# Inverse of the triangular matrices: Gauss steps on level matrices side by side, pairs in quarters

### What does this kernel compute?

```python
def step(S, inp):
    qt, kt, vt, gt, bt = inp
    S = S * jnp.exp(gt)[..., None]
    err = jnp.einsum('bhk,bhkv->bhv', kt, S)
    delta = bt[..., None] * (vt - err)
    S = S + kt[..., None] * delta[:, :, None, :]
    ot = jnp.einsum('bhk,bhkv->bhv', qt, S)
    return (S, ot)
```

### What was edited?

- All five `pairs(l)` run first, each in four quarters, with the norms, the last two gates and the turns of the values between the quarters. VectorE transposes each level's matrix and scales it by `cc` into `LL`, side by side with the other levels.
- `eliminate(l, h)` replaces `merge_a` and `merge_b`: level `l`'s factor (transposed by VectorE, spread to the block diagonal `Qd` by ScalarE, for half of the cells at a time) multiplies all levels that are left and the inverse, which is the last of the five matrices in `LL`. So a matmul has 128 columns at levels 0 and 1, then 96, 64 and 32, in place of 32, and its results lie in four PSUM banks, one per quarter of the cells. VectorE subtracts them, first the part that the next factor needs.
- The diagonal is computed behind the pairs, `R` is spread once, and the next group's four projections of values stand in halves between the eliminations; none is left at `join_a`.
- GpSimd's `scale` is rewritten with a helper, with the same operations of 2048 columns.

```diff
-        Bd = [sb(f"Bd{j}", [P, CELLS, P]) for j in range(2)]
+        Qd = sb("Qd", [P, CELLS, P])
+        LL = sb("LL", [P, SMALL, CELLS, NEAR])
         Aqc = sb("Aqc", [P, CELLS, NEAR])
-        Tc = sb("Tc", [P, CELLS, NEAR])
+        Tc = LL[:, SMALL - 1, :, :]
...
-                order += [(("diag", g), (diag_ready, g + 1))]
-                order += [(("pairs", g, l), (pairs_ready, SMALL * g + l + 1)) for l in range(SMALL)]
+                order += [(("pairs", g, l), (pairs_taken, SMALL * g + l + 1)) for l in range(SMALL)]
+                order += [(("diag", g), (diag_ready, g + 2))]
...
+        def product(g, l, h, q):
+            return ("p", g, l, h, q), (p_taken, 4 * (SMALL * g + l) + 2 * h + q + 1)
+
...
+        def product_units(h):
+            return (YU, DU) if h == 0 else (TU, ZU)
...
-                def spread_b(l):
-                    k = SMALL * grp + l
-                    act.wait_ge(b_ready, k + 1)
-                    if k >= 2:
-                        act.wait_ge(*YU.full(("a", *divmod(k - 2, SMALL))))
+                def spread_q(l, h):
+                    act.wait_ge(Q_turned, 2 * (SMALL * grp + l) + h + 1)
                     for j in range(NEARS):
-                        last = nc.scalar.activation(Bd[k % 2][near(j), :, near(j)], Bc[l][near(j), :, :], ACT.Copy)
-                    last.then_inc(Bd_spread, 1)
-
-                def spread_r(l):
-                    s = 1 << l
-                    act.wait_ge(R_ready, SMALL * grp + l + 1)
-                    if grp and l == 0:
+                        last = nc.scalar.activation(Qd[near(j), eight(h), near(j)], Rc[near(j), eight(h), :], ACT.Copy)
+                    last.then_inc(Q_spread, 1)
+
+                def spread_r():
+                    act.wait_ge(R_ready, grp + 1)
+                    if grp:
                         act.wait_ge(R_cleared, grp)
                     for j in range(NEARS):
-                        to, of = R[near(j), :, near(j)], Rc[near(j), :, :]
-                        if l:
-                            to, of = upper(to, s), upper(of, s)
-                        last = nc.scalar.activation(to, of, ACT.Copy)
+                        last = nc.scalar.activation(R[near(j), :, near(j)], Rc[near(j), :, :], ACT.Copy)
                     last.then_inc(R_spread, 1)
...
-                spread_b(0)
-                spread_b(1)
...
+                for h in range(2):
+                    spread_q(0, h)
                 take_near(0)
                 take_near(1)
-                if more:
-                    tap(SMALL - 3, grp + 1)
-                    silu(SMALL - 4, grp + 1)
-                act.wait_ge(pairs_ready, SMALL * (grp + 1))
+                for l in range(1, SMALL):
+                    spread_q(l, 0)
+                    if more:
+                        if l == 1:
+                            act.wait_ge(w_loaded, 48 * (grp + 2))
+                        tap(l - 1, grp + 1)
+                    spread_q(l, 1)
+                    if more and l > 1:
+                        silu(l - 2, grp + 1)
+                act.wait_ge(diag_ready, grp + 2)
                 for j in range(NEARS):
                     last = nc.scalar.activation(Aqk[near(j), :, near(j)], Aqc[near(j), :, :], ACT.Copy)
                 last.then_inc(aqk_spread, 1)
                 take_far(0)
-                act.wait_ge(T_ready, SMALL * (grp + 1))
+                act.wait_ge(p_taken, 4 * SMALL * (grp + 1))
                 nc.scalar.activation(Tm[near(0), :, near(0)], Tc[near(0), :, :], ACT.Copy)
                 nc.scalar.activation(Tm[near(1), :, near(1)], Tc[near(1), :, :], ACT.Copy).then_inc(tm_spread, 1)
                 take_far(1)
-                spread_r(SMALL - 1)
-                if more:
-                    tap(SLOTS - 1, grp + 1)
-                    silu(SLOTS - 2, grp + 1)
+                spread_r()
...
-                def merge_a(l):
-
-                    x = ("a", grp, l)
-                    pe.wait_ge(Bd_spread, SMALL * grp + l + 1)
+                def eliminate(l, h):
+
+                    pe.wait_ge(Q_spread, 2 * (SMALL * grp + l) + h + 1)
                     if l:
-                        pe.wait_ge(T_ready, SMALL * grp + l)
-                    pe.wait_ge(*YU.free(x))
...
+                        pe.wait_ge(p_taken, 4 * (SMALL * grp + l - 1) + 2 * (h + 1))
+                    else:
+                        pe.wait_ge(pairs_taken, SMALL * (grp + 1))
+                    levels = slice(l, SMALL) if l else slice(0, SMALL - 1)
+                    wide = NEAR * (levels.stop - levels.start)
+                    for q in range(2):
+                        x, units = ("p", grp, l, h, q), product_units(h)[q]
+                        pe.wait_ge(*units.free(x))
+                        for i in range(TPB):
+                            t = EIGHT * h + TPB * q + i
+                            for j in range(NEARS):
+                                out = units.tile(x)[near(j), i * wide:(i + 1) * wide]
+                                last = mm(out.rearrange("p (w n) -> p w n", n=NEAR), Qd[:, t, near(j)],
+                                          LL[:, levels, t, :])
+                        last.then_inc(units.written, 1)
...
+                gates(0, 0)
+                gates(0, 1)
                 norm(0)
-                gates(1)
+                gates(1, 0)
+                gates(1, 1)
                 if grp:
                     y_out(grp - 1, TPB - 2)
                     y_turn(grp - 1, TPB - 1)
                 norm(1)
-                gates(2)
                 norm(2)
                 if grp:
                     y_out(grp - 1, TPB - 1)
                 norm(3)
-                gates(3)
-                norm(4)
-                norm(5)
+                for l in range(SMALL):
+                    pairs(l, 0)
+                    if l < SLOTS:
+                        norm(SLOTS + l)
+                    pairs(l, 1)
+                    if l < 2:
+                        gates(2 + l, 0)
+                    elif l < SLOTS:
+                        turn_values(2 * (l - 2))
+                    pairs(l, 2)
+                    if l < 2:
+                        gates(2 + l, 1)
+                    elif l < SLOTS:
+                        turn_values(2 * (l - 2) + 1)
+                    pairs(l, 3)
                 diagonal()
-                pairs(0)
-                norm(6)
-                norm(7)
-                pairs(1)
+                near_pairs(0)
+                near_pairs(1)
+                if more:
+                    pe.wait_ge(w_loaded, 48 * (grp + 2))
                 for l in range(SMALL):
-                    merge_a(l)
-                    if l < 2:
...
+                    eliminate(l, 0)
+                    if more and l < SLOTS:
+                        project_part(l, grp + 1, 0)
+                    eliminate(l, 1)
+                    if more and l < SLOTS:
+                        project_part(l, grp + 1, 1)
                 far_pairs(0)
                 far_pairs(1)
                 join_a()
-                if more:
-                    project(SLOTS - 1, grp + 1)
                 join_b()
...
                 def take_pairs(l):
 
                     x = ("pairs", grp, l)
-                    s = 1 << l
+                    s, k = 1 << l, SMALL * grp + l
                     own = mask[:, l, :].unsqueeze(1).broadcast_to([P, CELLS, NEAR // 2])
                     own = own.rearrange("p i (n s) -> p i n s", s=s)
                     dve.wait_ge(*QU.full(x))
+                    dve.wait_ge(pairs_taken, k)
+                    dve.wait_ge(diag_ready, grp + 1)
+                    bank = QU.tile(x)
+                    sides = bank[:, :].rearrange("p (i w n s) -> p w i n s", i=CELLS, w=2, s=s)
+                    nc.vector.tensor_tensor(upper(Bc[l][:, :, :], s), sides[:, 0], own, ALU.mult).then_inc(b_ready, 1)
+                    nc.vector.copy_predicated(upper(Aqc[:, :, :], s), own.bitcast(I32), sides[:, 1]
+                                              ).then_inc(pairs_ready, 1)
+                    dve.wait_ge(b_ready, k + 1)
+                    dve.wait_ge(pairs_ready, k + 1)
+                    nc.vector.transpose(bank[:, :], flat(Bc[l][:, :, :])).then_inc(b_turned, 1)
+                    dve.wait_ge(b_turned, k + 1)
+                    if l == 0:
+                        dve.wait_ge(norm_ready, 2 * grp + 1)
+                    scale = cc[:, :].unsqueeze(2).broadcast_to([P, CELLS, NEAR])
                     if l:
-                        dve.wait_ge(pairs_ready, SMALL * grp + l)
-                    else:
...
+                        nc.vector.tensor_tensor(LL[:, l - 1, :, :], cells(bank[:, :], NEAR), scale, ALU.mult
+                                                ).then_inc(pairs_taken, 1)
+                        return
+                    nc.vector.tensor_tensor(cells(bank[:, :], NEAR), cells(bank[:, :], NEAR), scale, ALU.mult
```

(125 more changed lines are left out.)

89 lines of the change are left out of this document (23 added, 66 removed).

### Where does the old version spend its time?

The page is one execution under the profiler, slowest core; times in us unless marked ns, Lnnn a source line. Parts: engine busy times, 40 slices in busy tenths (PEclk is TensorE's granted clock), DMA queues, the critical chain, the costliest instruction groups (busy, mean ns, idle before and its releaser), DMA issues. The chain is left out here.

```text
span 1126.9 us, 29286 instructions; the slowest of 8 cores (1112.5 to 1126.9 us)
## 1 busy us (share of the span) xinstructions
PE 911.4 (81%) x12602; PEld 638.3 (57%) x12602; DVE 527.2 (47%) x1095; ACT 469.1 (42%) x1203; POOL 325.4 (29%) x191
## 2 busy tenths in 40 slices
PE   5675689856897558995567799984999899998998
PEld 3244477544775536764467556552556466666665
DVE  5854328554385434475322323246885333335333
ACT  2555365453654536455353321121885343333111
POOL 0547242563425634056343100016530000000000
PEclk9786789967999667897568989996999999999999
DMA  4264212432124321204220131403560004000341
GB/s 118 84 191 140 92 32 69 137 122 84 32 76 125 131 77 40 75 1 139 74 77 1 28 113 57 128 1 112 141 198 2 0 17 140 1 0 20 100 120 49
DMA packets 56080, 88.63 MB, mean 79 GB/s; under 512 B 6320, under 2 KB 25104, under 8 KB 55952
## 3 DMA queue, kind: packets, MB, share of 16 engines
q1 hardware_dynamic: 55680, 86.50, 24.5%
q10 hardware_dynamic: 272, 0.26, 0.1%
HBM read 82.56 MB, written 4.19 MB: 77 GB/s over the span
## 5 line engine op out<-in xcount | busy, mean ns | idle before, releaser
L640 POOL TENSOR_TENSOR KQ<-KT,dec 128x2048 f32<-128x2048 f32 x28 | 131.3, 4690 | 100.7 <-PE bankQ L907 62.5
L907 PE MATMUL bankP<-XT,W 128*128 128x512 f32 x192 | 109.0, 697 | 20.1 <-DVE VT L1262 11.2
L907 PE MATMUL bankQ<-KQ 128*32 128x32 f32 (+2 forms) x2944 | 68.5, 230 | 47.7 <-issue 46.9
L907 PEld LDWEIGHTS bankQ<-KQ 128*32 128x32 f32 (+1 forms) x2944 | 61.0, 139 | 53.1 <-issue 51.3
L789 ACT ACTIVATE R<-Rc 32x256 f32<-32x256 f32 (+1 forms) x80 | 36.8, 460 | 101.4 <-DVE Rc L1391 100.6
L1713 PE MATMUL e_bank_d<-e_dn,e_hT 128*128 128x256 f32 (+1 forms) x288 | 77.1, 398 | 0.0
L907 PEld LDWEIGHTS bankP<-XT,W 128*128 128x128 f32 x192 | 37.8, 218 | 60.9 <-issue 28.8
L1752 ACT ACTIVATE e_sg<-e_bank_g 128x512 f32<-128x512 f32 (+1 forms) x36 | 17.6, 490 | 121.8 <-PE e_bank_g L1699 121.8
L1764 DVE TENSOR_TENSOR e_hT<-e_sg,e_bank_u 128x512 f32<-128x512 f32 (+2 forms) x54 | 27.2, 508 | 82.7 <-PE e_bank_u L1699 69.0
L1713 PEld LDWEIGHTS e_bank_d<-e_dn,e_hT 128*128 128x128 f32 (+1 forms) x288 | 50.0, 188 | 26.1 <-issue 21.6
L907 PE MATMUL bankY<-Tc,Bd 128*32 128x32 f32 x2048 | 30.9, 225 | 38.3 <-issue 38.3
(11 more groups left out here) (305 smaller groups left out, 2038.0 us busy)
## 6 DMA issues: line engine op xcount, KB each, us to landing
dec<-decay SPq DMA_DIRECT2D x144, 256.0 KB
e_gu<-in_L_ffn_gate_up SPq DMA_DIRECT2D x18, 368.0 KB, 3.0
e_gu<-in_L_ffn_gate_up SPq DMA_DIRECT2D x9, 512.0 KB, 4.6
e_dn<-in_L_ffn_down SPq DMA_DIRECT2D x36, 128.0 KB, 3.4
l_W<-in_L_ffn_kv_wT SPq DMA_DIRECT2D x8, 512.0 KB, 10.1
decay<-KQ SPq DMA_DIRECT2D x9, 256.0 KB, 2.1
W<-in_L_attn_Wv SPq DMA_DIRECT2D x4, 512.0 KB, 4.8
W<-in_L_attn_Wk SPq DMA_DIRECT2D x4, 512.0 KB, 6.5
```

The lines of the kernel that those rows point to most:

```text
L640: nc.gpsimd.tensor_tensor(KQ[k % 2][:, 0, :], KT[:, :], d, ALU.mult).then_inc(scaled, 1)
L907: return nc.tensor.matmul(out, lhsT, rhs, start=first, stop=last)
```

### What were the times without the change?

| | |
|---|---|
| time, median of 3 runs | 1138.69 us (1130.99 to 1138.89) |
| profiled execution, its own time | 1128.73 us |
| its span on the slowest core | 1126.9 us (cores 1112.5 to 1126.9) |
| PE busy | 911.4 us (81%), 12602 matmuls |
| PE weight loads busy | 638.3 us (57%) |
| DVE busy | 527.2 us (47%) |
| ACT busy | 469.1 us (42%) |
| GpSimd busy | 325.4 us (29%) |
| mean granted TensorE clock | 0.878 of full speed on that core |

### Faster or slower?

The kernel now needs 2.8% more time.

The changed kernel is slower: 1166.17 us in the median of 4 runs (1162.24 to 1169.89) against 1134.84 us of the kernel before (4 runs, 1130.17 to 1138.89). The ratio is 1.0277, with a 95% interval of 1.0212 to 1.0342. In some executions of the experiments some cores ran at a lower clock; these executions are left out of the ratios but not out of the medians and ranges, and on the chip of the first four experiments only two of seven executions of the kernel before were free of it (1146.47 and 1148.64 us), too few for a ratio, so there the text compares the traces.

What follows compares the result with a forecast made beforehand. A group was taken as bound by a chain through engines: join at about 288 instead of 290.3 us, plus 2 us for the projection in three groups and few standstills, 3.5 us a group, 14 us: 1124 us, range 1092 to 1162.

Steps and rivals of the forecast that it cites:

- the decay loads "don't change": Ahead of the pairs: pairs still follow GpSimd's scales and unchanged decay loads; scale 2 not before its load, near 225.3 us.
- the start of the elimination: Second group, behind the pairs: scale 5 done at 255 us, near pairs done and elimination starting at 258 to 259 us.
- GpSimd's scale of level 4: Second group: norms of the queries between the quarters of pairs 3 make it slip from 242.0 to 246 us.
- the sum: All four groups: shorter stretch to the join, projection and fewer standstills give 3.5 us a group, 14 us in all.
- The elimination: Behind the pairs, up to the join: 6.5 us a level for the first four, 3 for the last, 29 us.
- The way to the other side: Elimination starts at half clock, 41 us instead of 29, about 10 us more per group, 1170 us; slower by over 1%: 0.27.
- Fewer standstills: TensorE: four fewer passes a group leave fewer standstills; small gain, because overlap between pairs and merges is lost.
- The projection that left the join: At the join: the projection that leaves it gives 2 us more in three groups.

Runs made afterwards that it cites:

- the first four experiments: Changed kernel with gate load behind all decay loads, 1135.74 us; plus third decay buffer, 1132.31; changed kernel without decay loads of levels 2 to 6, 1104.19; kernel before with gate load moved, 1145.36.

### Why was the prediction wrong?

The prediction was 1124 us, a gain of 14 us on the 1138.69 us then known of the kernel before, with a range of 1092 to 1162. The kernel took 1166.17 us, 31 us more than the kernel before (1134.84).

- **The step that failed** was the sentence that the decay loads "don't change", and with it the start of the elimination. The prediction let GpSimd's scale of level 4 slip by 4 us, from 242 to 246 us, for the norms alone. In the changed kernel it came 42.5 us behind the last output product of the group before (232.04 to 274.50), where it had been 30.2 us (211.81 to 242.01): a slip of 12 us. The elimination was to start 42 us after the group's first pairs could begin, which in the kernel before was 4.85 us behind that output product. By the same mark it started after 55 us (292.1).
- **What happened in its place.** The loads' code did not change, but what they wait for did. SyncE issues in order, and ahead of level 3's decay stands a wait for the fourth gate sum. The change had moved that sum on VectorE behind the second pairs and behind a scaling that itself waits for level 2's decay. The pause between the issues of levels 2 and 3 grew from 1.2 to 13.5 us. This is the main cause of the measured outcome. With the gate load moved behind the decay loads and nothing else changed, the attention block's last product starts at 626.5 us in the median of the cores, against 660.6 and 658.4 us in two profiles of the changed kernel and 629.9 us in the kernel before. That kernel takes 1135.74 us, where the kernel before took 1147.72 on that chip. Putting only the gate products and sums back ahead of the pairs brings the ratio to the kernel before from 1.0236 to 1.0050 on one chip.
- **What the sum would have been with that step right.** With the gate load moved, the elimination starts 43 us after that mark (predicted 42), partly because two misses cancel. The scale of level 4 came 3 us earlier than forecast (26.0 against 29.3 us behind the mark), and what lies between the end of the scale of level 5 and the elimination took 7 us, where 3 to 4 were forecast. The elimination then took 30.5 us up to the join, the first product behind it, instead of 29. So the second group reaches the join 78.5 us behind the last output product, exactly as long as before. The forecast gain of 3.5 us a group is not there: over four groups the block is 3.4 us shorter, in medians of the cores from two chips.
- **The elimination** was put at 29 us. In the changed kernel's second group it took 30.3 us up to the join. That wide matmuls of four blocks run side by side held: 64 records of 128 columns took 1.88 us at full clock (296.08 to 297.96), so 128 take 3.8 us, forecast 4.
- **The way to the other side** was that TensorE comes to the elimination at half clock and needs 41 us, 1170 us in all, which lay outside the range stated. The time is near that figure, by another way. TensorE did come to it slow: after its waits for GpSimd the granted clock was 0.61 from 234 to 292 us. But the rows show the step from 1.2 to 2.4 GHz within half a level of the elimination (32 records took 1.94, then 1.28, then 1.08 us), and 0.96 from 292 to 322 us.
- **Fewer standstills** were right in direction. Before, TensorE's pauses that no releaser explains add up to 20.6 us in the second group from 231 to 290 us; in the changed kernel's elimination there are none. In the whole block (40 to 670 us) they fell from 108 to 11 us. But TensorE's waits for GpSimd's scaled keys rose from 1 to 91 us, and with the gate load moved they are still 58 us. So in the traces these waits took the place of most of the pauses, even with the queue in order; that they come from running the pairs without merges between them was argued and not tested. With the gate load last, the kernel took 12 us less than the kernel before on one chip; there is no interval for it.
- **The projection that left the join** was put at 2 us a group; no run isolates it.

### What carries over to other kernels?

When work moves on one engine, look up who waits for its semaphore, and above all whether a DMA queue does: a queue that issues in order passes the delay on to every load behind that wait. Here a gate sum that moved back held up the issue of level 3's decay by 12 to 13 us in the second and third groups, though in the second its buffer was free. A load that is needed much later (here, gate weights for the next group) belongs behind those that are needed next, so that its wait holds nobody up. And a buffer wait in the profile is worth its length only if it ends last: here a third buffer took away a wait of 3 us ahead of one scale, and the elimination behind it began no earlier (48.5 us behind the last output product, against 48.8).

### What did the runs show of the hardware?

- TensorE's standstills may be instruction loading; that is read from counts, and no run tested it. With 2048 matmuls and 2048 weight loads fewer, the queue "instruction" moved 84 packets in place of 100: 256 instructions a packet of 16 KB. In the run with three buffers two pauses of the second group, of 2.91 and 2.04 us, are 128 matmuls apart (110 and 18; with their weight loads, 256 instructions), and among the 128-column matmuls right behind them there is none. Wide matmuls are not free of such pauses everywhere: with the decay loads of levels 2 to 6 left out, there is one of 2.49 us in the first group's elimination and one of 0.97 us in the second's. The Trainium skill's "Runtime: NRT & Kernel Launch", section "Instruction fetch mechanics", says the same block size and that crossing a block is mostly hidden. The block size agrees; if the pauses are such crossings, then for passes of small matmuls the trace disagrees, by these 2.91 and 2.04 us.
- GpSimd's 2048-column product takes 4.5 us alone and 5.5 us when VectorE's `scale_q` starts a moment before it (245.13, 1.22 us, then GpSimd at 245.17, 5.54 us). When GpSimd is first (227.43, 4.53 us), `scale_q` takes 4.26 us (228.78). So here the one that comes second waits for the other. The Trainium skill's "SBUF — State Buffer", section "Who interferes with whom", states this for a VectorE instruction with two SBUF inputs; the trace agrees. VectorE's work with one input in PSUM kept its 0.4 to 0.7 us beside GpSimd.
